# Unpacking three 4-bit matrices: a buffer for each packed matrix, and one half's product with its scales on GpSimd

## The diff under test

`packed` becomes three buffers, `moved` and `bits` two each, one a half; the added space lies where the third matrix's weights go later. The three loads are issued with no wait between them. VectorE shifts and masks half 1 and then half 0 ahead of the low parts of the matrix before, and multiplies half 0 alone; GpSimd multiplies half 1, for the first matrix ahead of its four differences of W_k and for the other two behind them. The semaphores become one a buffer.

```diff
@@ -140,10 +140,11 @@
             xn = w[:].rearrange("p k two -> p (k two)").rearrange("p (t d) -> p t d", d=DM)
 
             room = v_all[:].rearrange("p t d -> p (t d)").rearrange("p (r n) -> p r n", r=4)
-            packed = room[:, 0, :].bitcast(I32)
-            moved = room[:, 1, :].bitcast(I32)
-            top = moved.bitcast(I16).rearrange("p (n two) -> p n two", two=2)[:, :, 1]
-            bits = room[:, 2, :].bitcast(I16)[:, 0:2048]
+            ahead = cut("ahead_sb", W_DOWN, [3, 2048], I32)
+            packed = [room[:, 0, :].bitcast(I32), ahead[:, 0], ahead[:, 1]]
+            moved = [room[:, 1, :].bitcast(I32), ahead[:, 2]]
+            top = [x.bitcast(I16).rearrange("p (n two) -> p n two", two=2)[:, :, 1] for x in moved]
+            bits = [room[:, 2, :].bitcast(I16)[:, 2048 * n:2048 * n + 2048] for n in range(2)]
             st = cut("st_sb", W_SC + 384, [TB, 6])
             mv = cut("mv_sb", W_SC + 480, [TB, 2])
             rstd = cut("rstd_sb", W_SC + 512, [TB])
@@ -165,12 +166,13 @@
             exped = sem("z_exped", c)
             summed = sem("z_summed", c)
             zch = sem("z_chain", c)
-            packed_in = sem("packed_in", c)
+            packed_in = [sem(f"packed_in{m}", c) for m in range(3)]
             kv_scaled = sem("kv_scaled", c)
             scale_in = sem("scale_in", c)
             dch = sem("deq_chain", c)
-            unpacked = sem("unpacked", c)
-            w_ready = sem("w_ready", c)
+            unpacked = [sem(f"unpacked{n}", c) for n in range(2)]
+            masked = [sem(f"masked{n}", c) for n in range(2)]
+            w_ready = [sem(f"w_ready{n}", c) for n in range(2)]
             w_turned = sem("w_turned", c)
             w_hi_done = sem("w_hi_done", c)
             w_lo_done = sem("w_lo_done", c)
@@ -198,13 +200,22 @@
                         for k in range(3):
                             dst = scl[:, k, :].rearrange("p (n k) -> p n k", n=srcs[k][0].shape[1])
                             sp.dma_start(dst, srcs[k][1]).then_inc(scale_in, 16)
-                    else:
-
-                        sp.wait_ge(unpacked, 2 * m)
-                    sp.dma_start(packed.rearrange("p (n k) -> p n k", n=n), srcs[m][0]).then_inc(packed_in, 16)
+                    sp.dma_start(packed[m].rearrange("p (n k) -> p n k", n=n), srcs[m][0]).then_inc(packed_in[m], 16)
                     if m == 0:
                         for n, w_kv in enumerate(("W_k", "W_v")):
                             sp.dma_start(kv_raw[:, n], a["L0_attn_" + w_kv].rearrange("(k p) n -> p k n", p=P)).then_inc(kv_in, 16)
+
+            def scaled(eng, m, half):
+                eng.wait_ge(masked[half], m + 1)
+                if m:
+
+                    eng.wait_ge(w_turned, 8 * m)
+                else:
+
+                    eng.wait_ge(turned, 8)
+                eng.tensor_tensor(w[:, :, half].rearrange("p (s k) -> p s k", k=QB // 2),
+                                  bits[half].bitcast(F16).rearrange("p (s k) -> p s k", k=QB // 2),
+                                  scl[:, m, :].unsqueeze(2).broadcast_to([P, P, QB // 2]), ALU.mult).then_inc(w_ready[half], 1)
 
             @blk.vector
             def _(dve):
@@ -233,32 +244,23 @@
                 dc = Chain(dve, dch)
 
                 def codes(m, half):
-                    if m == 0 and half == 0:
+                    if m == 0 and half == 1:
                         dve.wait_ge(scale_in, 48)
 
                         dc.link(dve.tensor_scalar(scl[:], scl[:], 16384.0, None, ALU.mult))
-                    if half == 0:
-                        dve.wait_ge(packed_in, 16 * (m + 1))
-
-
-                    dve.tensor_scalar(moved, packed, 28 - 4 * half, 3, ALU.logical_shift_left,
-                                      ALU.arith_shift_right).then_inc(unpacked, 1)
-                    dve.wait_ge(unpacked, 2 * m + half + 1)
-                    if m or half:
-
-                        dve.wait_ge(w_ready, 2 * m + half)
-                    dc.link(dve.tensor_scalar(bits, top, -29184, None, ALU.bitwise_and))
-
-                def scaled(m, half):
-                    if m and half == 0:
-
-                        dve.wait_ge(w_turned, 8 * m)
-                    elif half == 0:
-
-                        dve.wait_ge(turned, 8)
-                    dve.tensor_tensor(w[:, :, half].rearrange("p (s k) -> p s k", k=QB // 2),
-                                      bits.bitcast(F16).rearrange("p (s k) -> p s k", k=QB // 2),
-                                      scl[:, m, :].unsqueeze(2).broadcast_to([P, P, QB // 2]), ALU.mult).then_inc(w_ready, 1)
+                    if half == 1:
+                        dve.wait_ge(packed_in[m], 16)
+
+
+                    if m:
+                        dve.wait_ge(masked[half], m)
+                    dve.tensor_scalar(moved[half], packed[m], 28 - 4 * half, 3, ALU.logical_shift_left,
+                                      ALU.arith_shift_right).then_inc(unpacked[half], 1)
+                    dve.wait_ge(unpacked[half], m + 1)
+                    if m:
+
+                        dve.wait_ge(w_ready[half], m)
+                    dve.tensor_scalar(bits[half], top[half], -29184, None, ALU.bitwise_and).then_inc(masked[half], 1)
 
                 def split(m, n):
                     dve.wait_ge(w_hi_done, 8 * m + n + 1)
@@ -266,13 +268,12 @@
                                       f32(hi[m][:, 4 * n:4 * n + 4, :]), ALU.subtract).then_inc(w_lo_done, 1)
 
                 for m in range(3):
+                    codes(m, 1)
                     codes(m, 0)
                     if m:
                         for n in range(8):
                             split(m - 1, n)
-                    scaled(m, 0)
-                    codes(m, 1)
-                    scaled(m, 1)
+                    scaled(dve, m, 0)
 
                 zc = Chain(dve, zch)
                 dve.wait_ge(z_ready, 1)
@@ -319,12 +320,15 @@
 
             @blk.gpsimd
             def _(pool):
+                scaled(pool, 0, 1)
                 for kt in range(KT):
                     for n in range(2):
                         pool.wait_ge(wkh_done, 2 * kt + n + 1)
                         pool.tensor_tensor(wk[1][:, kt, n].rearrange("p e (h i) -> p e h i", h=4), k_view(kt, n),
                                            f32(wk[0][:, kt, n]).rearrange("p e (h i) -> p e h i", h=4),
                                            ALU.subtract).then_inc(wkl_done, 1)
+                for m in range(1, 3):
+                    scaled(pool, m, 1)
 
             @blk.tensor
             def _(pe):
@@ -343,7 +347,8 @@
                                             start=(n == 0), stop=(n == 3))
                     if m == 2:
                         ins.then_inc(z_ready, 1)
-                    pe.wait_ge(w_ready, 2 * m + 2)
+                    for n in range(2):
+                        pe.wait_ge(w_ready[n], m + 1)
                     for n in range(8):
                         if 8 * m + n >= 7:
 
```

## The computation

```python
def dequant_nvfp4(W_packed, scales, block=32):
    low = W_packed & 15
    high = W_packed >> 4 & 15
    idx = jnp.stack([low, high], axis=-1).reshape(N, -1)
    vals = NVFP4_LUT[idx]
    vals = vals.reshape(N, K // block, block) * scales[:, :, None]
    return vals.reshape(N, K)
...
xn = _layernorm(x)
s = attention(xn)
g = silu(ffn(xn, gate_W_packed, gate_scales, up_W_packed, up_scales, down_W_packed, down_scales))
x = x + s * g
```

## Baseline

| | |
|---|---|
| median of 3 runs | 2189.67 us (2189.2 to 2190.28) |
| the profiled execution | 2186.47 us, span 2184.7 us |
| busy in the span: TensorE, VectorE, ScalarE, GpSimd | 96%, 78%, 65%, 54% |
| granted TensorE clock, 0 to 24, 24 to 36.3, 36.3 to 80 us | 1.00, 0.53, 0.70 |
| VectorE's products, line 259 (128x2048), six | 2283 ns least, 2293 median, 2711 most |
| VectorE's shifts, line 244, six | 1313 ns mean; idle before them 2.5 and 1.6 us for the loads of the second and third packed matrix |
| GpSimd's differences, line 325 (128x256), four | 1464 ns least, 1715 median, 2780 most |
| first matmul of the MLP | 76.71 us |

### Its profile

One profiled execution on the slowest core, in us unless ns is written; L12 is line 12 of the kernel. 1 busy time (PEld: TensorE's weight loads), 2 busy tenths in 40 slices (PEclk: granted clock), 3 DMA queues, 4 the chain that ended last, 5 costly groups with the idle time before them and its releaser, 6 DMA issues. The chain is left out here.

```text
span 2184.7 us, 40259 instructions
## 1 busy us (share of the span) xinstructions
PE 2098.1 (96%) x14945; PEld 1689.8 (77%) x14945; DVE 1705.3 (78%) x2756; ACT 1429.0 (65%) x2482; POOL 1189.7 (54%) x1431
## 2 busy tenths in 40 slices
PE   6899998999959999999999999999999999999988
PEld 5688886877737888888788788888888888888767
DVE  8777776188848888888888888888888888888555
ACT  2344442223348888888888888888888888888543
POOL 1000003244426777777777778777777777777500
PEclk7899999999978999999999999999999999999999
DMA  4000008444441121212121222122121212121265
GB/s 121 1 1 1 1 0 189 106 157 182 176 155 40 58 76 50 79 50 79 55 74 55 70 59 74 55 70 63 62 67 57 72 57 72 55 74 50 88 210 180
DMA packets 118258, 171.60 MB, mean 79 GB/s; under 512 B 34097, under 2 KB 44721, under 8 KB 117937
## 3 DMA queue, kind: packets, MB, share of 16 engines
q1 hardware_dynamic: 101136, 150.16, 22.2%
q10 hardware_dynamic: 16928, 18.88, 2.8%
HBM read 111.25 MB, written 57.74 MB: 77 GB/s over the span
## 5 line engine op out<-in xcount | busy, mean ns | idle before, releaser
L1226 DVE TENSOR_REDUCE nmax<-ps 128x1 f32<-128x1024 f32 x512 | 624.4, 1219 | 218.5 <-PE ps L1106 218.3
L1169 ACT ACTIVATE prob<-ps,nmax 128x1024 f32<-128x1024 f32 x512 | 578.8, 1138 | 11.7 <-DVE wl L1229 9.9
L1177 ACT ACTIVATE pt<-ps 128x512 f32<-128x512 f32 x768 | 428.2, 596 | 213.7 <-PE ps L1117 213.7
L1117 PEld LDWEIGHTS ps<-ident_sb,prob 128*128 128x128 f32 x4096 | 439.5, 141 | 115.1 <-issue 92.7
L1117 PE MATMUL ps<-ident_sb,prob 128*128 128x128 f32 x4096 | 522.1, 279 | 0.7 <-ACT pt L1177 0.7
L1132 PE MATMUL ps<-pt,v_all 128*64 128x256 f32 x4096 | 520.3, 396 | 0.6 <-DVE o_t L1257 0.6
L1132 PEld LDWEIGHTS ps<-pt,v_all 128*64 128x64 f32 x4096 | 426.5, 225 | 43.6 <-issue 43.6
L1106 PE MATMUL ps<-k_hi,qa 64*128 64x512 f32 x2048 | 395.6, 422 | 24.3 <-POOL k_lo L1324 14.3
L789 POOL TENSOR_TENSOR rope_ab<-rope_tu 128x1024 f32<-128x1024 f32 x40 | 95.7, 2396 | 438.0 <-DVE rope_tu L884 436.4
L1106 PEld LDWEIGHTS ps<-k_hi,qa 64*128 64x128 f32 x2048 | 194.8, 186 | 139.7 <-issue 53.8
L1308 POOL TENSOR_TENSOR prob<-prob,wl 128x192 f32<-128x192 f32 (+1 forms) x512 | 282.6, 584 | 10.0
(11 more groups left out here) (140 smaller groups left out, 2999.8 us busy)
## 6 DMA issues: line engine op xcount, KB each, us to landing
qf<-q_scr SPq DMA_DIRECT2D x256, 128.0 KB, 2.8
q_scr<-rope_ab SPq DMA_DIRECT2D x32, 512.0 KB, 3.1
c_scr<-c_st ACTq DMA_DIRECT2D x32, 512.0 KB, 2.7
c_sb<-c_scr SPq DMA_DIRECT2D x64, 256.0 KB, 3.0
r_sb<-r_scr SPq DMA_DIRECT2D x128, 128.0 KB, 2.9
o_scr<-o_t SPq DMA_DIRECT2D x64, 256.0 KB, 2.0
o<-o_scr SPq DMA_DIRECT2D x64, 256.0 KB, 3.0
k_scr<-rope_ab SPq DMA_DIRECT2D x8, 512.0 KB, 7.8
```

The costliest lines, as they stand in the source:

```text
L1117: ins = pe.transpose(ps[:, t_bank(v, half), (cc % 4) * P:(cc % 4 + 1) * P], prob[:, v % NU, cc * P:(cc + 1) * P], ident[:])
L1169: act.activation(prob[:, u % NU], ps[:, s0:s0 + 2, :].rearrange("p a n -> p (a n)"), ACT.Exp, bias=nmax[:, u % NU:u % NU + 1], accum_out=s ...
L1177: act.activation(pt_view(v, half), t_view(v, half), ACT.Copy).then_inc(t_taken1[0] if half else t_taken0, 1)
L1226: dve.tensor_reduce(nmax[:, u % NU:u % NU + 1], src, X, ALU.max, negate=True).then_inc(max_done, 1)
```

## Forecast, written ahead of the run

VectorE's chain was taken to set when TensorE's transposes of the second and third matrix start; 2.6 us won at the second, 5.4 in all by the third, moving all that follows: 2184.2 us, range 2180.0 to 2188.0.

## Measured

The kernel needs nearly the same time, 0.32% less.

The changed kernel takes 2182.17 us (median of 8 runs, 2180.74 to 2184.38) against 2189.43 us (8 runs, 2187.52 to 2190.89): a ratio of 0.9968, 95% interval 0.9958 to 0.9979, so 4.6 to 9.2 us faster, 7.3 by the medians. The profiled execution took 2181.58 us, span 2179.8 us.

The account below looks back on a forecast made before the run.

Parts of the forecast that it names:

- Three things leave the path: VectorE's path before each transposes' start: second half's shift and mask, 2.5 and 1.6 us load waits, one product to GpSimd.
- Nothing is won for the first matrix: First matrix's transposes: no gain, since TensorE's small matmuls hold it until 36.3 us anyway.
- GpSimd's product takes 3.9 to 4.8 us: GpSimd's product for half 1: 1.9 to 2.3 ns a column over 2048 columns, estimated 3.9 to 4.8 us.
- the sum: Second matrix: 42.8, GpSimd 4.4, VectorE 2.3, giving 49.6; third adds 5.0, 4.9, 0.8 and 2.3, giving 62.7 us.
- No overlap of the two products: GpSimd's and VectorE's products: one waits for the other; with full overlap the gain would be some 9 us, not 5.4.
- The second matrix's transposes start at 49.6 us, the third's at 62.7: TensorE's transposes: second matrix 2.6 us earlier; third at 62.7 against 68.1, so 5.4 us won in all.
- the wait of VectorE for GpSimd: Third matrix, between VectorE's low parts and its product: about 0.8 us of waiting for GpSimd.
- The strongest way to the other side: GpSimd's product at contended pace, 15 us, bounds every matrix; third starts near 87, kernel about 2208 us; chance of slower 0.08.

## Afterwards

### Why the prediction was right

The forecast was 2184.2 us, 5.4 us of gain, with a range of 2180 to 2188; 2182.17 us was measured, a gain of 7.3 by the medians. The mechanism was right; the gain was put about a quarter too low.

The main cause of the faster time is that VectorE, on which TensorE waits for each unpacked matrix, has less to do and no longer waits for loads between two of them (what is left is 0.29 us for GpSimd): from the start of the second matrix's transposes to the start of the third's it took 15.90 us before and 12.08 after, and the third starts 7.04 us earlier (61.08 against 68.12). All that follows in the first phase moved by the same amount, and the MLP begins at 69.66 us instead of 76.71. Of the 7.04 us, by one profile of each kernel, the buffers and early loads alone brought 2.56, the shifts and masks ahead of the low parts 2.00 more, and GpSimd's product the last 2.48: with loads alone the third start was at 65.56 us, with both products kept on VectorE at 63.56. The times fall in the same order: 2185.46 and 2183.53 us where before took 2188.2, and 2182.17 where before took 2189.4. The last step is surest in a kernel with GpSimd's product for the second and third matrix alone: it took 2180.87 us where the one with both products on VectorE, timed beside it, took 2183.53. How the first 4.56 us part into loads and masks is uncertain by up to 0.8 us, since the first matrix's transposes began that much later in the profile with loads alone. The parts do not add in any order. With GpSimd's product alone, without the early masks, the third start came 1.33 us later than before and the kernel took 2189.18 us, not told apart from before (2188.2).

Point by point:

- *Three things leave the path: the second half's shift and mask, the waits for loads, one product.* The waits and the product did. The shift and mask stay VectorE's work: with both products on VectorE, doing them ahead won 1.74 us at the second start, where they filled a wait for ScalarE, and 0.26 from there to the third. What they also do is to make GpSimd's input ready before the low parts.
- *Nothing is won for the first matrix.* Right: TensorE's small matmuls hold it until 36.1 us. But something was lost behind it. GpSimd's product there held up VectorE's mask by 3.35 us (4.58 against 1.23), and the low parts began only at 41.58 us; TensorE waited 1.23 us for the first of them. GpSimd's four differences of W_k, 7.83 us, stretched four more of VectorE's instructions by 1.9 us in all, about as before (1.8). With the first matrix left to VectorE the second start was 1.58 us earlier, at 47.42 (0.31 of it because that execution's first shift began earlier), but the times do not tell the two kernels apart (2180.87 against 2182.17 us).
- *GpSimd's product takes 3.9 to 4.8 us, 4.4 in the sum.* Too high: 3.68 us, 1.80 ns a column, a little under the cheapest row before, 1472 ns for 768 columns or 1.92 ns.
- *No overlap of the two products.* Right as a mechanism. In five meetings VectorE's instruction began 0.14 to 0.15 us before GpSimd's recorded end, however long that took. The Trainium skill, "SBUF — State Buffer", section "Who interferes with whom", says that a VectorE instruction with two SBUF inputs and a GpSimd instruction that reads SBUF exclude each other, as do a VectorE instruction in a two-port mode and a GpSimd instruction, and that the one issued second waits until the first has ended. This trace agrees for the product of two SBUF inputs, 2.58 us in place of 2.29; the mask, 4.58 us, fits if it runs in a two-port mode, which no row here shows. The same section says that a VectorE instruction with at most one SBUF input, outside the two-port modes, does not contend. It agrees there too: the low parts, which have one operand in PSUM, took 4.86 us beside GpSimd's product and 4.88 without it.
- *The second matrix's transposes start at 49.6 us, the third's at 62.7* (the terms as written add up to 49.5 and 62.6). Measured 49.00 and 61.08. For the second the sum put VectorE's product behind the whole of GpSimd's, from 47.2 us; it came at 46.36 and began at 46.65, since GpSimd's product was 0.7 us shorter than the sum had it. For the third the mis-sized term is the wait of VectorE for GpSimd, 0.8 us in the sum and measured 0.29: GpSimd's product ran beside the low parts almost to its end, and VectorE came 0.43 us before it. The four shifts and masks took 4.8 us, not 5.0. That the first matrix was turned out at 42.97 us, where the sum had 42.8, is luck: the transposes began 0.37 us earlier and were 0.65 shorter, and the wait of 1.23 us, which the sum did not have, made up for it.
- *The strongest way to the other side: GpSimd's product takes 15 us, the kernel 2208.* It took the contended differences of W_k for GpSimd's own pace. Those differences were long because of what VectorE did beside them: four took 7.57 us before, and 3.82 us, from 35.24 to 39.06, in the kernel with the early loads and masks left out and only the product given to GpSimd, where VectorE stood idle until 37.17.

One thing stays open. The profiled executions of before and of the changed kernel differ by 4.9 us of span, not 7, for the most part since in that of the changed kernel the MLP's first 4 us ran at a granted clock of 0.59, in that of before at 1.00, which cost 1.6 us. So it is chance, and no support, that this 4.9 lies near the forecast 5.4. In the four other kernels that stretch had 0.58 to 0.69, also where only the loads were changed. The medians move about as the third start does (with the loads alone 2.7 us faster against 2.56, with both products on VectorE 4.7 against 4.56, and changed 7.3 against 7.04; by the 27 runs of before that the others were timed against, the last would be 6.0). That would fit if before, too, mostly runs that stretch at the lower clock, and its profiled execution, 2186.47 us, is indeed as short as the shortest of those 27 (2186.38, median 2188.2). With one profile of before that is argued, not shown.

### What to carry to other kernels

Between two pieces of a chain, write down all that the bounding engine does and all that it waits for: work moved ahead wins only as much as it fills of that engine's idle time, and work given to a slower engine wins only if its inputs are ready early enough for it to run beside something else. Two engines that exclude each other still pay off together if the one's instruction runs beside work of the other that it does not shut out, here low parts read out of PSUM, which took no longer for it. Do not give the second engine work where nothing is waiting for it: here that delayed the next piece by up to 1.6 us in the traces, though the times did not show it.

### What the runs showed of the hardware

- GpSimd's product of 128x2048, a 16-bit operand times scales broadcast over 16 columns and written to every second 32-bit word, took 3.67 to 3.69 us in seven of eight cases, and 4.58 in the one that met VectorE's shift. If it ran its usual 3.68 us once it began, it stood still there for 0.90 us, until 27.84 us, 0.16 us before the shift's end at 28.00: by this one case the exclusion works in both directions.
- GpSimd's product took 3.68 us beside the low parts and 3.67 us beside an idle VectorE: instructions of VectorE that read PSUM cost it nothing that can be seen.
- The MLP's first matmuls were at a granted clock of 0.58 to 0.69 for 4 us in five of the six profiled executions, behind 2.0 to 3.3 us of TensorE's idling, and at 1.00 in one, behind 2.74 us. The idle time just ahead of them does not tell these apart.
